# Feed-forward weights summed and quantised during self attention, and the work around the last drain reordered

## The diff under test

ScalarE's sums of |w| now happen in steps 7 to 10 of batch 0's self attention, from a copy of the weights loaded into memory that batch 1's keys and values are yet to use; the weights are loaded again later into batch 0's dead keys and values, and rounded, bounded and finished in steps 3 to 15 of batch 1's self attention, in halves. The key buffer of batch 0 becomes a lasting buffer that also takes the quantised weights. Batch 0's feed-forward normalisation is split over steps 8 and 9, its transposes move from step 9 to 10. Of batch 0's four convolutions one stays in the drain and three come behind it; its SiLUs all follow the drain, the fourth piece's taps move behind the tail's first reductions. Names of feed_forward that moved are no longer defined there.

```diff
+        self.spare = sb("spare", [P, 4096])
+        self.w_abs, self.w_mean, self.w_scale = sb("w_abs", [P, 2, 2]), sb("w_mean", [P, 2]), sb("w_scale", [P, 2])
+        self.ones, self.minus_round, self.plus_round = sb("ones", [P, P]), sb("minus_round", [P, 1]), sb("plus_round", [P, 1])
...
-    kq = [sb(f"kq{b}", [P, H // 2, 2, T]) for b in range(B)]
+    kq = [core.spare[:, :].rearrange("p (a n t) -> p a n t", n=2, t=T), sb("kq1", [P, H // 2, 2, T])[:, :, :, :]]
...
+def forward_weights(nc, core, t, before):
+    F = 1024
+    ROUND = 1.5 * 2.0 ** 23
+    PIECES, HALVES = 4, 2
+    def sem(name):
+        return core.sem("g_" + name)
+    sources = [t["f_w1"].rearrange("(k p) n -> p k n", p=P), t["f_w2"].rearrange("(k p) n -> p k n", p=P)]
+    w_q = [core.spare[:, 1024 * n:1024 * n + 1024].bitcast(bf16).rearrange("p (k n) -> p k n", n=src.shape[2])
+           for n, src in enumerate(sources)]
+    v_flat = [v[:, :, :].rearrange("p t c -> p (t c)") for v in before.v_tok]
+    summed = [v_flat[1], before.kq[1][:, 4:8, :, :].rearrange("p a n t -> p (a n t)")]
+    rounded = [core.spare[:, 2048:4096], v_flat[0]]
...
+    def sync(sp):
+        def load_for_sums():
+            for n in (1, 0):
+                sp.dma_start(matrix(summed[n], n), sources[n]).then_inc(sums_loaded, 16)
+        def wait_for_sums():
+            sp.wait_ge(w_abs_done, 2 * HALVES)
+        def load_again(n):
+            if n == 0:
+                sp.wait_ge(before.s_ready.sem, before.s_ready.after(0, 16))
+            else:
+                sp.wait_ge(before.pv_done.sem, before.pv_done.after(0, 16))
+            sp.dma_start(matrix(rounded[n], n), sources[n]).then_inc(weights_loaded[n], 16)
+    def gpsimd(pool):
+        def constants():
+            nc.gpsimd.memset(ones[:, :], 1.0).then_inc(consts_made, 1)
+            nc.gpsimd.memset(minus_round[:, :], -ROUND).then_inc(consts_made, 1)
+            nc.gpsimd.memset(plus_round[:, :], ROUND).then_inc(consts_made, 1)
+        def round_weights(n, piece):
+            if n == 0 and piece == 0:
+                pool.wait_ge(w_step, 2)
+            if piece == 0:
+                pool.wait_ge(weights_loaded[n], 16)
+            w = rounded[n][:, 512 * piece:512 * piece + 512]
+            nc.gpsimd.tensor_scalar(w, w, w_scale[:, n:n + 1], ROUND, ALU.mult, ALU.add).then_inc(w_rounded[n], 1)
+    def scalar(act):
+        def sum_weights(n, half):
+            act.wait_ge(sums_loaded, 32)
+            w = half_of(summed[n], half)
+            nc.scalar.activation(w, w, ACT.Abs, accum_out=w_abs[:, half, n:n + 1]).then_inc(w_abs_done, 1)
+        def finish_weights(n, half):
+            if n == 0 and half == 0:
+                act.wait_ge(consts_made, 4)
+            act.wait_ge(w_bounded[n], half + 1)
+            flat = core.spare[:, 1024 * n:1024 * n + 1024].bitcast(bf16)
+            nc.scalar.activation(half_of(flat, half), half_of(rounded[n], half), ACT.Identity,
+                                 bias=minus_round[:, 0:1]).then_inc(w_quantised[n], 1)
+    def vector(dve):
+        def mean_of_weights():
+            dve.wait_ge(w_sum_ready, 1)
+            nc.vector.tensor_scalar(w_mean[:, :], sum_bank, 1.0 / (D * F), 1e-5, ALU.mult,
+                                    ALU.max).then_inc(w_step, 1)
+            dve.wait_ge(w_step, 1)
+            nc.vector.reciprocal(w_scale[:, :], w_mean[:, :]).then_inc(w_step, 1)
+        def bound_weights(n, half):
+            w = half_of(rounded[n], half)
+            dve.wait_ge(w_rounded[n], PIECES // HALVES * (half + 1))
+            nc.vector.tensor_scalar(w, w, ROUND + 1.0, ROUND - 1.0, ALU.min, ALU.max).then_inc(w_bounded[n], 1)
+    def tensor(pe):
+        def sum_weights(values):
+            pe.wait_ge(consts_made, 3)
+            pe.wait_ge(w_abs_done, 2 * HALVES)
+            pe.wait_ge(before.y_lo_done.sem, before.y_lo_done.after(0, values))
+            for half in range(HALVES):
+                last = nc.tensor.matmul(sum_bank, ones[:, :], w_abs[:, half, :], start=(half == 0),
+                                        stop=(half == HALVES - 1))
+            last.then_inc(w_sum_ready, 1)
+        def sums_read():
+            pe.wait_ge(w_step, 1)
+    return Phase(sync, gpsimd, scalar, vector, tensor, 0), ForwardWeights(
+        w_q, w_mean, w_quantised, minus_round, plus_round)
...
-    w_in = [sb(f"w{n + 1}_in", list(src.shape)) for n, src in enumerate(sources)]
...
-    SILU_ORDER = ((0, 2, 1, 3, 4, 5, 6, 7), tuple(range(NF)))
+    SILU_ORDER = ((0, 1, 2, 3, 4, 6, 5, 7), tuple(range(NF)))
...
-        def sum_weights(n, half):
-            if n == 0 and half == 0:
-                wait_for_memory(act)
-            act.wait_ge(weights_loaded[n], 16)
-            at = slice(F * half, F * half + F)
-            nc.scalar.activation(act_out[:, n, :, :].rearrange("p f t -> p (f t)")[:, at],
-                                 flat(w_in[n][:, :, :])[:, at], ACT.Abs,
-                                 accum_out=w_abs[:, half, n:n + 1]).then_inc(w_abs_done, 1)
-        def finish_weights(n):
-            if n == 0:
-                act.wait_ge(consts_made, 4)
-            act.wait_ge(w_bounded[n], 1)
-            nc.scalar.activation(flat(w_q[n][:, :, :]), flat(w_in[n][:, :, :]), ACT.Identity,
-                                 bias=minus_round[:, 0:1]).then_inc(w_quantised[n], 1)
...
-                dve.wait_ge(consts_made, 2)
+                dve.wait_ge(edges_made, 1)
...
+        W_SUM_STEP, W_BOUND_STEPS, W_FINISH_STEPS = 11, [6, 7, 13, 14], [7, 9, 14, 15]
         block = ctx.enter_context(nc.Block())
         @block.sync
         def _(sp):
             load_constants()
             for g in range(1, GROUPS):
                 moves(0, g)
+            load_for_sums()
             load_weights()
             for g in range(GROUPS):
+                if g == 2:
+                    wait_for_sums()
                 moves(1, g)
+            load_again(0)
             load_cross_weights()
+            load_again(1)
             load_cross()
             load_forward()
...
+            weight_constants()
             for b in range(B):
                 for h in HEADS:
                     a_step(b, h, b == 0, True, b < LAST)
+                    if b == LAST and 3 <= h < 7:
+                        round_weights(0, h - 3)
+                    if b == LAST and 10 <= h < 14:
+                        round_weights(1, h - 10)
                     if b == LAST:
                         if h == 12:
                             x_start()
...
                         constants()
                     if b == LAST and h == 7:
                         reciprocal_deviation(0)
-                    if b == LAST and h >= 13:
+                    if b == LAST and 13 <= h < 15:
                         first_tap(0, h - 13)
                     n = 16 * b + h - 9
                     if 0 <= n < 12:
                         diagonal(n)
-                    n = 16 * b + h - 16
-                    if 0 <= n < 8:
-                        round_weights(n // 4, n % 4)
             x_step(B, 0, False, False, False)
+            first_tap(0, 2)
             first_tap(0, 3)
             reciprocal_deviation(1)
             for u in range(4):
...
         def _(act):
             for b in range(B):
                 for h in HEADS:
                     a_step(b, h, b == 0, True, b < LAST)
+                    if b == 0 and 7 <= h < 11:
+                        sum_weights(1 - (h - 7) // 2, (h - 7) % 2)
+                    if b == LAST and h in W_FINISH_STEPS:
+                        finish_weights(*divmod(W_FINISH_STEPS.index(h), 2))
                     if b == LAST:
                         if h in X_HI_STEPS:
                             x_start(X_HI_STEPS.index(h))
...
                     if b == 0 and h < attention.drain:
                         a_step(B, h, False, False, False)
                     x_step(b, h, b == 0, True, b < LAST)
-                    if b == 0 and h == 10:
-                        sum_weights(0, 0)
-                    if b == 0 and h == 11:
-                        sum_weights(0, 1)
-                    if b == 0 and h == 12:
-                        sum_weights(1, 0)
-                    if b == 0 and h == 13:
-                        sum_weights(1, 1)
-                    if b == LAST and h == 7:
-                        finish_weights(0)
                     if b == LAST and h == 10:
                         copy_xt(0)
                         copy_row1(0)
-            load_silu()
             for h in range(cross.drain):
                 x_step(B, h, False, False, False)
                 if h == 3:
-                    silu(0, 0)
-                    silu(0, 2)
-            for f in (1, 3, 4, 5, 6, 7):
+                    load_silu()
+            for f in (0, 1, 2, 3, 4, 6, 5, 7):
                 silu(0, f)
             copy_row1(1)
             copy_xt(1)
-            finish_weights(1)
             for f in range(4):
```

(118 more changed lines are left out.)

19 lines of the change are left out of this document (9 added, 10 removed).

## What the kernel has to compute

```python
x = x + self_attention(layernorm(x))          # 16 heads of 64, rotary, causal
x = x + cross_attention(layernorm(x), ctx)    # 16 heads of 16, 256 keys
x = x + ffn(layernorm(x))

def act_quant(x):                             # per row, to 8 bits
    scale = 127.0 / clip(max(abs(x), axis=-1), 1e-05)
    return clip(round(x * scale), -128, 127) / scale

def weight_quant(w):                          # whole matrix, to -1, 0, 1
    scale = 1.0 / clip(mean(abs(w)), 1e-05)
    return clip(round(w * scale), -1, 1) / scale

def ffn(x):                                   # w1: 1024 x 256, w2: 256 x 1024
    h = act_quant(x) @ weight_quant(w1).T
    h = silu(depthwise_conv1d(h, conv_w, 3 taps along the sequence) + conv_b)
    return act_quant(h) @ weight_quant(w2).T
```

## Baseline

| what | value |
|---|---|
| device time, median of 3 runs | 242.64 us (227.7 to 243.19) |
| the profiled execution's own time | 226.43 us |
| its span, slowest core (core 3) | 224.4 us |
| spans of the 8 cores | 222.8 to 224.4 us |
| mean granted TensorE clock, by core | 0.967 to 0.977 |
| busy share of the span: PE, DVE, ACT, POOL | 87%, 71%, 59%, 53% |
| DMA: bytes moved | 14.99 MB |

### Its profile

How to read it: one execution, slowest core, us unless ns; L and a number is a source line. 1 busy time by engine, 2 the same in 40 slices (tenths; PEclk the granted TensorE clock), 3 DMA queues, 4 the chain that set the end, 5 groups by cost and what they waited for, 6 DMA issues and landing times. The chain is left out here.

```text
span 224.4 us, 4387 instructions; the slowest of 8 cores (222.8 to 224.4 us)
## 1 busy us (share of the span) xinstructions
PE 195.5 (87%) x1426; PEld 148.9 (66%) x1426; DVE 159.0 (71%) x407; ACT 131.8 (59%) x399; POOL 118.7 (53%) x210
## 2 busy tenths in 40 slices
PE   1798999999999999999999898898647899489784
PEld 1576377756777787877788685696335567368672
DVE  1169757997798448779376886577978667839975
ACT  2100335765568766878677889959829485253650
POOL 0337536783669329547627886579937570102100
PEclk9999999999999999999999999999995899959999
DMA  5874951483032393000000480000000000000002
GB/s 124 193 245 140 210 142 38 99 255 84 0 94 67 62 315 103 0 4 0 0 3 0 110 272 1 4 0 0 3 0 0 1 3 0 0 3 0 1 0 93
DMA packets 13062, 14.99 MB, mean 67 GB/s; under 512 B 2672, under 2 KB 9584, under 8 KB 13040
## 3 DMA queue, kind: packets, MB, share of 16 engines
q1 hardware_dynamic: 12848, 14.46, 24.1%
q10 hardware_dynamic: 192, 0.26, 0.3%
HBM read 10.00 MB, written 0.52 MB: 47 GB/s over the span
## 5 line engine op out<-in xcount | busy, mean ns | idle before, releaser
L946 POOL TENSOR_SCALAR x_prob<-x_prob,x_rden 128x256 f32<-128x256 f32 x64 | 30.8, 494 | 19.2 <-DVE x_rden L1134 19.2
L373 POOL TENSOR_TENSOR s_rotated<-s_straight,s_crossed 128x512 f32<-128x512 f32 x16 | 20.4, 1275 | 19.0 <-DVE s_crossed L517 18.9
L381 POOL TENSOR_SCALAR s_prob<-s_prob,s_rden 128x128 f32<-128x128 f32 x32 | 18.4, 576 | 17.7 <-DVE s_rden L552 17.6
L1042 ACT ACTIVATE x_prob<-score,x_nmax 128x256 f32<-128x256 f32 x44 | 20.7, 492 | 8.4 <-DVE x_nmax L1129 8.4
L1270 PE MATMUL turned<-ident,x_prob 128*128 128x128 f32 x128 | 20.9, 289 | 0.7 <-POOL x_prob L946 0.7
L441 ACT ACTIVATE s_prob<-score,s_nmax 128x128 f32<-128x128 f32 x21 | 7.8, 372 | 23.1 <-DVE s_nmax L546 23.1
L1270 PEld LDWEIGHTS turned<-ident,x_prob 128*128 128x128 f32 x128 | 14.3, 144 | 6.3 <-issue 2.7
L546 DVE TENSOR_REDUCE s_nmax<-score 128x1 f32<-128x128 f32 (+1 forms) x42 | 12.9, 348 | 6.9 <-PE score L671 6.8
L633 PE MATMUL out_bank<-s_xt,s_wqk 128*128 128x256 f32 x64 | 16.8, 407 | 0.3 <-DVE s_crossed L517 0.2
L1129 DVE TENSOR_REDUCE x_nmax<-score 128x2 f32<-128x512 f32 x22 | 14.9, 679 | 1.7 <-PE pair L1254 1.7
L633 PE MATMUL pair<-s_xt,s_wqk 128*128 128x256 f32 x64 | 15.3, 381 | 0.6 <-DVE s_crossed L517 0.6
(11 more groups left out here) (220 smaller groups left out, 625.7 us busy)
## 6 DMA issues: line engine op xcount, KB each, us to landing
s_kq<-s_rotated SPq DMA_DIRECT2D x60, 64.0 KB, 2.1
s_wqk<-a_w_qk SPq DMA_DIRECT2D x8, 256.0 KB, 7.7
f_w_in<-f_w SPq DMA_DIRECT2D x2, 1024.0 KB, 8.8
s_wv<-a_w_v SPq DMA_DIRECT2D x2, 512.0 KB, 8.0
x<-x SPq DMA_DIRECT2D x2, 256.0 KB, 6.2
x<-a_w_o SPq DMA_DIRECT2D x1, 512.0 KB, 5.4
s_stage<-a_w_o SPq DMA_DIRECT2D x1, 512.0 KB, 7.1
x_prob<-c_w_k SPq DMA_DIRECT2D x1, 512.0 KB, 4.8
```

What stands on the lines that cost most here:

```text
L373: nc.gpsimd.tensor_tensor(rotated[:, g % 2, :, n % 2, :], straight[:, n % 2, :, :], crossed[:, n % 2, :, :], ALU.add).then_inc(rotated_don ...
L381: nc.gpsimd.tensor_scalar(pr[:, 0:P], pr[:, 0:P], rden[:, h % 4, 0:1], 1.0, ALU.mult, ALU.mult)
L946: last = nc.gpsimd.tensor_scalar(pr, pr, rden[:, h % 4, q:q + 1], 1.0, ALU.mult, ALU.mult)
L1042: last = nc.scalar.activation(prob[:, t % 4, at], s_bank(b, t)[:, at], ACT.Exp, bias=nmax[:, t % 4, q:q + 1], accum_out=den[:, t % 4, q:q ...
```

## Measured

New time over old: 1.0108, so slower.

The changed kernel takes 230.34 us (median of 20 runs) beside 227.77 us for the kernel before in the same 20 rounds; the ratio of the two is 1.0108, 95% interval 1.0071 to 1.0146, so the change made the kernel 1.1% slower. Both kernels have some executions at 238 to 244 us, with a lower granted clock on some cores (8 of the kernel before's 20, the 242.64 us shown above among them); the medians are over all executions, and each ratio compares the others.

What follows compares the result with a forecast made beforehand. TensorE was taken to bound the kernel wherever fed. Some 9 us of savings, less 1 to 2 us for additions and up to 1 us in the tail, gave about 7 us net: 242.64 to 235 us, range 217 to 238 us.

Steps and rivals of the forecast that it cites:

- the price of what is added: Self attention: added passes delay chains feeding TensorE and 2 MB of loads stand ahead of other transfers, costing 1 to 2 us.
- the strongest way to a slower time: Self attention step 7: weights land late, ScalarE stops, TensorE starves, some 10 us, about 246 us; slower by over 2%: 0.12.
- There is room on average: Self attention, 65 to 95 us: ScalarE has 7.5 us free, VectorE 9, GpSimd 11, so added passes fit on average.
- The sums taken out of cross attention: Cross attention: ScalarE is busy all 6 us while summing weights; removing the sums saves about 2 us of TensorE idling.
- The finishing and bounding passes taken out: Cross attention: taking these weight passes out was to save 1 to 1.5 us.
- The normalisation in two steps: Cross attention: splitting batch 0's normalisation saves about half of a 3.5 us hole and perhaps 1.5 us of low clock.
- a hole of 3.5 us: Cross attention, 162 to 168 us: TensorE works 2.44 of 6 us; about half the hole was to go.
- Drain and tail: Three convolutions leave the nearly full drain and fill TensorE's later wait, saving 2 to 3 us; tail costs up to 1.
- The feared wait of batch 1's copies behind a late SiLU: Tail: copying batch 1's scales waits behind the SiLU of batch 0's late taps, costing up to 1 us.
- the 3.8 us hole: Drain: TensorE waits 3.81 us for VectorE; the three moved convolutions were to fill this time.
- The level: Whole kernel: 235 us expected from a median of 242.64 us, with the kernel's own timings at 227.7 to 243.19 us.

## Looking back

### Why the prediction was wrong

- **The outcome and its cause.** The change was forecast to make the kernel some 7 us faster and made it 1.1% slower (ratio 1.0108). The main cause is one wait: ScalarE stopped in step 7 of batch 0's self attention for 5.3 to 8.6 us, by core, until the first copy of the feed-forward weights had landed. With the two loads issued ahead of the last move of keys, 8.4 us earlier, and everything else left in place, the wait was zero and the ratio became 0.9798 (0.9733 to 0.9863). So the wait costs about 3.1% or 7 us (2 to 4% by the two intervals, from different rounds), and turns a gain of 2.0% into a loss.
- **The step that failed: the price of what is added.** The prediction gave self attention 1 to 2 us for all the added passes and loads. They measured 12.3 us on the slowest core, of which 1.1 were given back in cross attention: 8.4 us from head 6 to head 10 of batch 0, where the wait is, 0.8 us up to head 2 of batch 1, and 3.1 us from there to head 14. The loads were known to stand in that queue, and three lines of the trace before (core 3) could be set beside each other: the last moves of batch 0's keys, VectorE's maximum for step 7, whose exponentials ScalarE has done at 46.4 us, where the first sum would stand, and the landing of the two feed-forward weights, 1 MB each, issued 0.5 us apart (the first two lines give start us, us, engine and line, the third KB each and the median us to landing):

```profile
39.55 1.82 SPq L305 DMA_DIRECT2D s_kq<-s_rotated  x3
...
44.16 0.61 DVE L546 TENSOR_REDUCE s_nmax<-pair 128x1 f32<-128x128 f32 x2
...
f_w_in<-f_w SPq DMA_DIRECT2D x2, 1024.0 KB, 8.8
```

  That left about 5 us for 2 MB, from 41.4 to 46.4 us, and the two loads had landed after 7.0 and 10.6 us, the second some 11 us after the first was issued. As an estimate from these numbers ScalarE would wait some 6 us. The step treated the added bytes as traffic and did not set the time of issue against the time of need. This very mechanism was named as the strongest way to a slower time, with 10 us, which is near the 8.4 us; but slower by over 2% was given a chance of 0.12, where this comparison made the wait the likeliest case.
- **The average hid a chain.** "There is room on average" was argued from busy shares. The room was there, and it did not help in batch 1: with the rounding and bounding passes of GpSimd and VectorE left out, the 3 us from head 2 to head 14 were gone, and the ratio was 0.9707 where it was 0.9798 with them (2.0 us by the traces up to head 10 of cross attention). In the 42 us from 80 to 122 us TensorE was busy for 39.94 us with the passes and 41.46 without (core 7). Without the wait, what is added still cost 2.8 us net, against the 1 to 2 of the forecast.
- **The sums taken out of cross attention: right.** Forecast 2 us, measured 2.1 us between heads 10 and 14 of batch 0.
- **The finishing and bounding passes taken out: right, a little more.** Forecast 1 to 1.5 us. Measured 1.1 us from head 14 of batch 0 to head 6 of batch 1, and 0.8 us in the two heads behind.
- **The normalisation in two steps: wrong.** Forecast was half of a hole of 3.5 us and 1.5 us of clock. With the two steps alone the stretch from head 6 to head 8 of batch 1 got 2.0 us shorter, but the six heads behind it 1.8 us longer on five cores and over 4 us on three, so they gain nothing. VectorE's second part stands a step later, and so do the transposes that need it: TensorE waited 2.33 us for it in the changed kernel, 2.12 before, and the granted clock still fell, to 0.61 and 0.82 in the next 12 us (core 7). The hole was spread and not filled.
- **Drain and tail: right.** Forecast 2 to 3 us in the drain less up to 1 us in the tail. The drain measured 2.0 us and the tail another 0.5. The feared wait of batch 1's copies behind a late SiLU is there (TensorE waits 1.99 us) and was paid for by the 3.8 us hole that closed to 0.29. With the new order and the two-step normalisation alone, and the weights handled as before, the ratio was 0.9930 (0.9862 to 0.9999).
- **The level.** The forecast of 235 us was worked out from 242.64 us, the median of three runs; over 20 runs the same kernel's median is 227.77 us. The range of 217 to 238 us was wide because those three lay 15 us apart, and that it held the 230.34 us says nothing for the reasoning.

What stays open: sums moved three steps later had no wait of their own, yet the ratio was 1.0028 (0.9933 to 1.0123), since the moves and loads behind them then came late (waits of 5.50 and 5.38 us). A better place of the second copy was not tried. Why the heads behind the normalisation take 14.2 us on most cores and 17.3 on some, with the same program, is not shown; it set the slowest core with the loads early (222.0 us, six others at 218.5 to 219.2).

### What to carry to other kernels

When work on loaded data is moved to an earlier stage, set two times beside each other before looking at busy shares: when its load can be issued (behind what does it stand in the queue, and what do those entries wait for), plus the measured landing time of such a load there, against when the engine will reach it. An engine's instruction list is in order, so a wait for such data stops everything that stands behind it: here 2 MB needed in 5 us stopped the exponentials, and through them TensorE, and cost 3.1% where the rest of the change gained 2.0%. When such work is put off instead, look at what waits for its end: sums three steps later held up the moves and loads behind them. Before splitting a block on an engine that TensorE waits for, ask when the consumer of its second half gets it; here TensorE's wait for it stayed, 2.33 us against 2.12.

### What the runs showed of the hardware

- Two 1 MB loads issued 0.5 us apart by every core landed after 7.0 and 10.6 us in the kernel before (core 3). In the changed kernel, issued 0.6 us apart and with 1 MB more behind them, they landed after 9.1 and 13.0 us on core 7, and the second after 9.6 to 12.1 us on the others. Core 7 moved 254 and 258 GB/s in the two windows of 6 us from 44 to 56 us, at a DMA share of 0.92 and 0.96, and core 5 325 GB/s in the second. The Trainium skill, HBM Reference, section Specifications (TRN2), gives about 358 GB/s for each core when both of a pair stream; the traces lie below that. By that figure alone, as an estimate, 2 MB would take 5.9 us; the measured landing decides.
- The cost of TensorE's stop is more than the stop: after 5.54 us without work, the granted clock was 0.50 of full, the 1.2 GHz level, from 56 to 62 us on core 7, and TensorE was busy for 5.11 of these 6 us.
- Cores that ran the same program waited 5.3 to 8.6 us for the same load. The core that waited least ended first (220.0 us) and the one that waited longest ended last (227.7); before the change they lay within 1.6 us. The metric takes the slowest core, and here it was the one with the slowest load.
- The same program and nearly the same waits can be granted the clock differently: with the loads early, core 7 had 0.72 and then 1.00 in the 12 us from 168 to 180 us, and core 6 had 0.54 and 0.50, and took 17.3 us for six heads against 14.2.
- The Trainium skill, DMA: Bandwidth & Descriptors, section Rules for kernel authors, advises to issue a DMA early and to wait on its semaphore late. The run with the loads 8.4 us earlier agrees: its wait was zero and the ratio fell from 1.0108 to 0.9798.
